# Second edge layer of a graph network: one landing awaited per scatter, and four buffers for sums and target indices

## The chip, the cores and the metric

The kernel runs on one core of a Trainium2 chip. The metric is the device time of one execution in microseconds (us). A core has five engines with a program of their own: TensorE (PE), VectorE (DVE), ScalarE (ACT), GpSimd (POOL) and SyncE (SP). Transfers that SP and POOL issue are carried out by the core's 16 DMA engines.

## The reference, cut to what matters

Four message-passing layers over 50,000 nodes and 50,000 edges, each followed by a residual sum and a layer norm. The change touches only the second:

```
gate = silu(edge_attr @ W1.T + b1) @ W2.T + b2
gate = gate + sum(emb[atom_z[src]] * (emb[atom_z[dst]] @ adaptW.T))
cw   = where(distances < 6, 0.5 * (cos(pi * distances / 6) + 1), 0)
mj   = node_mult[dst]
msg  = gate * h[dst] * (cw * mj)[:, None]
agg  = segment_sum(msg, src);  tot = segment_sum(mj, src)
x    = layernorm(h + agg / clip(tot, 1e-8))
```

Edges are sorted by `dst`, not by `src`. So `h[dst]` can be read from a few neighbouring blocks of nodes, but the sums over `src` go to any row of a table.

## The kernel before

**Tiles and groups.** 392 tiles of 128 edges are worked off in 49 iterations (`IT`) of 8 tiles, an iteration in two groups (`g` = 0, 1) of four tiles (`Q`). Below, a group is counted through: n = 2 it + g, 98 of them.

**One group, engine by engine.** PE transposes the edge attributes (`rows1`, L1218), multiplies by W1 (`hidden1`, L1224), selects the node rows with one-hot matrices (`select1`, L1240) and multiplies by W2 (`gates1`, L1250). DVE makes an equality matrix of the tile's sources (L1912), adds the parts of the selected rows (L1927, L1929), and forms the messages (L1931 to L1940, all in `messages1`). PE multiplies the equality matrix by the messages (`equal1`, L1258), so that every edge's row holds the sum over all edges of its tile with the same source. ACT copies these sums from PSUM to `osum` (`sums1`, L996). DVE works out the target rows into `idxs` (`targets1`, L1901 and L1902): one edge of each source keeps its row, the others go to a spare block. POOL scatters (`scatter`, L805): an indirect DMA per tile adds 128 rows of 50 numbers to a table in HBM. Tile k of every group goes to table k, one of four, and the tables are summed after the layer.

**One-hots and loads.** DVE also makes the one-hot matrices for the group after the next (`onehots1`, L1890), `w` per group: w is 2 in iterations 0 to 15, 3 in 16 to 33, 4 in 34 to 48. SP loads two iterations' worth of inputs, in two bursts per iteration: the node rows (L591, L592; their size grows with w) when `select1` has freed the slot, and the edges' rows (L578, L579, L585, L586) when DVE has counted semaphore `rs` up, behind L1933. `onehots1` and `rows1` wait for the second burst.

**What orders the scatters.** Two scatters into the same table must not be in flight together. Semaphore `sc[g * 4 + k]` counts the landings of table k in groups of parity g. Before a group POOL waits until the sums (`oc`) and targets (`sx`) are there and until all four tables have landed for the group before; then it issues four scatters. `osum` and `idxs` have two buffers, one per parity. So `sums1` and `targets1` of group n wait until all four scatters of group n-2 have landed. Behind `sums1` on ACT stand `gate1` (L976) and `high1` (L986, L987) of a later group, and PE's `gates1` waits for `gate1`. All engines follow an order written out by hand; `pairs1` unrolls two iterations per loop turn, with the first and last of each stretch of w peeled off, `turns` one.

Of the kernel before, what the change touches and what calls it, by code (L numbers as in the profile page):

```python
# [5 lines left out]
I32 = mybir.dt.int32  # L6
BF16 = mybir.dt.bfloat16
FP16 = mybir.dt.float16
ALU = mybir.AluOpType
# [5 lines left out]
H = 48  # L15
# [6 lines left out]
U = 8  # L22
IT = T // U
Q = 4
# [6 lines left out]
C1 = H + 2  # L31
# [14 lines left out]
CM = C1 + 1  # L46
# [56 lines left out]
def is_reg(v):  # L103
    return not isinstance(v, int)


def wait(eng, sem, v):

    if is_reg(v) or v > 0:
        eng.wait_ge(sem, v)  # L110


def turns(eng, n, body):

    body(0)
    with eng.Fori(1, n - 1) as i:
        body(i)
    body(n - 1)
# [9 lines left out]
def pairs1(eng, body):  # L128

    for it in range(2):  # L130
        body(it, it, SEL[0][2], SEL[0][2])
    for n, (a, b, w, _) in enumerate(SEL):
        last = b - b % 2
        with eng.Fori(max(a // 2, 1), last // 2 - 1) as q:
            body(q * 2, 0, w, w)
            body(q * 2 + 1, 1, w, w)
        after = SEL[n + 1][2] if n + 1 < len(SEL) else w
        body(last - 2, 0, w, w)
        body(last - 1, 1, w, after)
    body(IT - 1, 0, w, None)  # L140


class Layer1:
# [27 lines left out]
        return it * 16 + self.turns * 16  # L171

    def again(self, it):
        return self.gathered or is_reg(it) or it > 0

    def next(self, it, g):
        return (it, 1) if g == 0 else (it + 1, 0)
# [5 lines left out]
def inside(it):  # L183
    return is_reg(it) or 0 <= it < IT
# [11 lines left out]
def build(nc, x, src, dst, attr, ew, ew1, ntype, nvec, W1, b1, W2, b2, emb, adaptW, gamma, beta,  # L196
          L2W, L2b, L3W, L3b, L3g, L3be, out):
    ctx = ExitStack()
    with ctx:
        def sb(name, shape, dt=F32):  # L200
            return ctx.enter_context(nc.sbuf_tensor(name, shape, dt))
# [4 lines left out]
        def dram(name, shape, dt=F32):  # L206
            return nc.dram_tensor(name, shape, dt, kind="Internal").ap()
# [8 lines left out]
        aggs = [dram(f"agg{k}", (P * T + P, C1)) for k in range(TABLES)]  # L216
# [12 lines left out]
        ACC = sb("ACC", [P, TA * C0])  # L229
# [18 lines left out]
        trash, halfpi, epsc, valid = (pcol[:, a:a + 1] for a in (0, 2, 3, 4))  # L248
# [27 lines left out]
        idxs = sb("idxs", [P, 2, Q], I32)  # L276
# [29 lines left out]
        o = 0  # L306
# [18 lines left out]
        dtra = lcol  # L325
# [5 lines left out]
        attT = [ACC[0:2 * R, 600 + 256 * s:856 + 256 * s] for s in range(2)]  # L331
        hid = [ACC[0:2 * H + 1, 1112 + 256 * s:1368 + 256 * s] for s in range(2)]
        msg = [ACC[:, 1700 + 208 * s:1908 + 208 * s].rearrange("p (k c) -> p k c", k=Q) for s in range(2)]
        osum = [ACC[:, 2116 + 208 * s:2324 + 208 * s].rearrange("p (k c) -> p k c", k=Q) for s in range(2)]
        hsum = [ACC[:, 2540 + 192 * s:2732 + 192 * s].rearrange("p (k c) -> p k c", k=Q) for s in range(2)]
        usum = [ACC[:, 2930 + 132 * s:3062 + 132 * s].rearrange("p (k c) -> p k c", k=Q) for s in range(2)]
        pow2, thr = ACC[:, 3200:3201], ACC[:, 3201:3202]
# [6 lines left out]
        idf = [ACC[:, 5316 + 4 * g:5320 + 4 * g] for g in range(2)]  # L344
# [32 lines left out]
        psum = ctx.enter_context(nc.psum_tensor("psum", [P, 8, 512], F32))  # L377
# [45 lines left out]
        one = Layer1(sem)  # L423
        gen = Layer1(sem, one)
# [247 lines left out]
        def _(pool):  # L672
# [5 lines left out]
            def tick(v):  # L678
                if is_reg(v):
                    pool.sem_inc(s_tick)  # L680
# [113 lines left out]
            pool.memset(ACC[:, 5400:5400 + NBS * RS], 0.0).then_inc(s_acz, 1)  # L794
            pool.wait_ge(s_zero, 16 * TABLES * (IT + 1))

            def scatter(S, it, g):
                n = S.group(it, g)
                pool.wait_ge(S.oc, n * 1 + 1)
                pool.wait_ge(S.sx, n * 1 + 1)  # L800
                for k in range(Q):
                    wait(pool, S.sc[(1 - g) * Q + k], S.scattered(it) + 16 * g)
                tick(it)
                for k in range(Q):
                    pool.indirect_dma_start(aggs[k][:, :], bass.IndirectOffsetOnAxis(ap=idxs[:, g, k:k + 1], axis=0),  # L805
                                            osum[g][:, k, 0:C1], None, compute_op=ALU.add).then_inc(S.sc[g * Q + k], 16)

            def body1(it):
                scatter(one, it, 0)
                scatter(one, it, 1)  # L810
            turns(pool, IT, body1)

            def fetch1(it, g):
                n = it * 2 + g
                wait(pool, gen.ms, gen.group(it, g) - 1)
                wait(pool, gen.ga, n * (32 * Q))
                tick(it)
                pool.tensor_copy(idx[:, g, :], gdst[:, bass.ds(it * U + g * Q, Q)]).then_inc(gen.ix, 1)
                pool.wait_ge(gen.ix, n * 1 + 1)
                tick(it)  # L820
                for k in range(Q):
                    at = bass.IndirectOffsetOnAxis(ap=idx[:, g, k:k + 1], axis=0)
                    pool.indirect_dma_start(gath[g][:, k, :], None, tabh[:, :], at).then_inc(gen.ga, 16)
                    pool.indirect_dma_start(gatu[g][:, k, :], None, tabu[:, :], at).then_inc(gen.ga, 16)

            def general1(it):
                for g in range(2):
                    a = gen.next(it, g)
                    if inside(a[0]):
                        fetch1(*a)  # L830
                    scatter(gen, it, g)
            pool.wait_ge(s_flag, 4)
            more = pool.value_load(flag1[0:1, 0:1], min_val=0, max_val=T * P)
            with pool.If(more > 0):
                for k in range(U):
                    pool.wait_ge(one.sc[k], 16 * IT)
                for k in range(Q):
                    pool.wait_ge(s_ga[k], 16 * IT)
                    pool.wait_ge(s_ga[Q + k], 16 * IT)
                pool.wait_ge(s_gzd, 16 * TABLES * (IT + 1))  # L840
                fetch1(0, 0)
                turns(pool, IT, general1)


            for layer in range(1, 3):
# [16 lines left out]
        def _(act):  # L862
            def tick(v):
                if is_reg(v):
                    act.sem_inc(s_tick)
# [102 lines left out]
            def rows1(S, it, g):  # L968
                n = S.group(it, g)
                act.wait_ge(S.at, n * 1 + 1)  # L970
                act.copy(attT[g], psum[0:2 * R, g, 0:2 * P]).then_inc(S.ac, 1)
# [14 lines left out]
                act.copy(hsum[g].rearrange("p (b k) c -> p b k c", b=2), ps[:, :, :, 0:H]).then_inc(S.hs, 1)  # L986
                act.copy(usum[g].rearrange("p (b k) c -> p b k c", b=2), ps[:, :, :, RH:RH + GE + 1]).then_inc(S.hs, 1)  # L987

            def sums1(S, it, g):
                n = S.group(it, g)  # L990
                act.wait_ge(S.os, n * 1 + 1)
                if S.again(it):
                    for k in range(Q):
                        act.wait_ge(S.sc[g * Q + k], S.scattered(it))
                tick(it)
                act.copy(osum[g][:, :, 0:CM], psum[:, 2 + g, Q * H:Q * H + Q * CM].rearrange("p (k c) -> p k c", k=Q)).then_inc(S.oc, 1)  # L996

            def layer1(S):
                def body(it):
                    for g in range(2):  # L1000
                        a, b = S.next(it, g), S.prev(it, g)
                        if inside(a[0]):
                            rows1(S, *a)
                        if inside(b[0]):
                            sums1(S, *b)
                        if inside(a[0]):
                            gate1(S, *a)
                            high1(S, *a)
                rows1(S, 0, 0)
                gate1(S, 0, 0)  # L1010
                high1(S, 0, 0)
                turns(act, IT, body)
                sums1(S, IT - 1, 1)
            act.wait_ge(s_acz, 3)
            layer1(one)
            act.wait_ge(s_flag, 4)
# [75 lines left out]
        def _(pe):  # L1092
# [111 lines left out]
            def body0(it, w, _):  # L1204
                group0(it, 0, w)
                group0(it, 1, w)
# [179 lines left out]
        def _(dve):  # L1386
            own = Own(dve, s_dv)
            V = nc.vector

            def link(ins):  # L1390

                dve.wait_ge(s_dv, own.add(ins))
# [5 lines left out]
            def tick(v):  # L1398
                if is_reg(v):
                    dve.sem_inc(s_tick)  # L1400
# [490 lines left out]
                sync()  # L1891
                dve.sem_inc(S.oht)

            def targets1(S, it, g):
                n = S.group(it, g)
                dve.wait_ge(S.oc, n * 1 + 1)
                if S.again(it):
                    for k in range(Q):
                        dve.wait_ge(S.sc[g * Q + k], S.scattered(it))
                tick(it)  # L1900
                link(V.scalar_tensor_tensor(idf[g], osum[g][:, :, H + 2], thr, dtra[:, bass.ds(it * U + g * Q, Q)], ALU.is_lt, ALU.mult))  # L1901
                V.tensor_scalar(idxs[:, g, :], idf[g], trash, None, ALU.add).then_inc(S.sx, 1)  # L1902

            def messages1(S, it, g, s):
                n = S.group(it, g)
# [37 lines left out]
            def layer1(S):  # L1943
                def body(it, s, w, after):
                    own.renew()
                    for g in range(2):
                        messages1(S, it, g, s)
                        if after is not None:
                            onehots1(S, it + 1, g, after, 1 - s)
                        b = S.prev(it, g)  # L1950
                        if inside(b[0]):
                            targets1(S, *b)
                    own.renew()
                own.renew()
                onehots1(S, 0, 0, SEL[0][2], 0)
                onehots1(S, 0, 1, SEL[0][2], 0)
                pairs1(dve, body)
                targets1(S, IT - 1, 1)
                own.renew()
            layer1(one)  # L1960
            more = V.value_load(flag1[0:1, 0:1], min_val=0, max_val=T * P)
# [218 lines left out]
```

## Time and profile before

| | us |
|---|---|
| median of 3 runs (lowest, highest) | 4309.01 (4308.24, 4312.74) |
| the profiled execution: time, span | 4317.48, 4315.7 |
| second edge layer: first and last scatter start | 1098.2, 2166.8 |
| POOL busy in the whole span, in L805 | 1852.8, 611.3 |
| mean of one scatter on POOL | 1.559 |

Times in rows are counted from the start of the span. The idle time of an engine is put down to the instruction that released it last. "issue" means that nothing in the profile was waited for. "DMA to landing" counts from the start of the issuing instruction to the semaphore of the landed transfer. The DMA share is the mean busy share of the 16 DMA engines. In the rows on stretches the columns are PE, PEld (weight loads), DVE, ACT and POOL; PEclk is TensorE's granted clock as a share of 2.4 GHz.

### The profile page before, as it was taken

The numbers are of one execution on the slowest core, as the hardware profiler recorded it, in microseconds if no ns is written. First come the engines' busy times: TensorE is split into PE (matmuls) and PEld (weight loads), VectorE is DVE, ScalarE is ACT, GpSimd is POOL, SyncE is SP. The second block draws the span as 40 slices with busy tenths as digits, with TensorE's granted clock in tenths as the row PEclk, the third lists the DMA queues.
The fourth block names the chain that finished last, engine by engine and source line by source line (L and its number), as shares of the span: only waits on it lengthen the run. The fifth ranks groups of instructions, "written<-read, shape, count | busy, mean of one in ns | idle before, by whom it ended". The sixth has DMA issues, their size and how long they took to land. (4 is left out here: it accounts for less than half of the span.)

```text
span 4315.7 us, 65548 instructions
## 1 busy us (share of the span) xinstructions
PE 2195.2 (51%) x16733; PEld 1793.9 (42%) x16734; DVE 2524.2 (58%) x6636; ACT 665.1 (15%) x1414; POOL 1852.8 (43%) x1973
## 2 busy tenths in 40 slices
PE   3667999400554555666544423345566653345530
PEld 2457999400443444444422212334455542234310
DVE  5454554687544444454469994344577753445688
ACT  1300000354111111111112220000043320000031
POOL 1267776200455555555600007777500027777300
PEclk9755555555555555666666665555555555555765
DMA  4734443211545666666433321111100011111013
GB/s 119 238 98 119 119 112 91 63 57 68 109 80 89 106 106 106 110 110 113 67 127 145 145 93 27 29 28 29 21 36 36 36 36 29 29 28 29 12 32 57
DMA packets 549950, 332.75 MB, mean 77 GB/s; under 512 B 431336, under 2 KB 484375, under 8 KB 549880
## 3 DMA queue, kind: packets, MB, share of 16 engines
q1 hardware_dynamic: 455240, 276.22, 23.4%
q0 software_dynamic: 94080, 55.29, 10.6%
q8 instruction: 32, 0.52, 0.1%
q10 hardware_dynamic: 560, 0.40, 0.0%
q14 instruction: 38, 0.31, 0.0%
HBM read 195.40 MB, written 136.35 MB: 77 GB/s over the span
## 5 line engine op out<-in xcount | busy, mean ns | idle before, releaser
L713 POOL DMA_INDIRECT A<-tab,idx x1176 | 1137.9, 968 | 397.9 <-issue 286.7
L805 POOL DMA_INDIRECT agg<-ACC,idxs x392 | 611.3, 1559 | 487.1 <-DMA agg<-ACC,idxs 355.4
L1743 DVE TENSOR_TENSOR ACC<-ACC,psum 128x98 f32 (+5 forms) x1176 | 358.4, 305 | 698.3 <-PE psum L1317 381.0
L1317 PE MATMUL psum<-A,oneh 128*128 128x48 bf16 x6960 | 430.7, 213 | 309.2 <-DMA A<-tab,idx 272.1
L1200 PE MATMUL psum<-A 128*128 128x49 f32 x2320 | 522.5, 414 | 69.6 <-DVE A L1729 39.9
L1200 PEld LDWEIGHTS psum<-A 128*128 128x128 f32 x2320 | 505.6, 330 | 86.5 <-DVE A L1729 58.4
L1317 PEld LDWEIGHTS psum<-A,oneh 128*128 128x128 bf16 x6960 | 344.0, 114 | 352.3 <-issue 205.8
L703 POOL COPY idx<-gsrc 128x4 int32 (+1 forms) x294 | 60.2, 205 | 855.2 <-DMA tab<-A 431.4
L1314 PE MATMUL psum<-oneb,oneh 128*128 128x1 bf16 x1160 | 179.2, 174 | 319.6 <-DMA A<-tab,idx 221.2
L1250 PE MATMUL psum<-wsm,ACC 97*128 97x96 f32 x392 | 106.2, 423 | 435.6 <-ACT ACC L976 435.6
L1298 PE MATMUL psum<-ACC,ident 128*128 128x350 f32 x448 | 165.3, 536 | 241.2 <-DMA ACC<-agg 241.2
L1314 PEld LDWEIGHTS psum<-oneb,oneh 128*128 128x128 bf16 x1160 | 132.7, 114 | 362.5 <-issue 183.5
L1901 DVE SCALAR_TENSOR_TENSOR ACC<-ACC,cols 128x4 f32<-128x4 f32 x98 | 21.8, 223 | 446.4 <-ACT ACC L996 445.7
L1250 PEld LDWEIGHTS psum<-wsm,ACC 97*128 97x128 f32 x392 | 86.1, 306 | 471.4 <-issue 408.8
L1732 DVE TENSOR_SCALAR oneh<-iota,relc 128x256 bf16<-128x256 f16 (+2 forms) x784 | 208.4, 332 | 102.0 <-DVE ACC L1743 98.7
L1240 PE MATMUL psum<-ACC,oneh 128*128 x1168 | 245.9, 396 | 0.0
L1337 PE MATMUL psum<-bd,oneh 97*128 97x96 f32 (+1 forms) x784 | 183.3, 428 | 109.0 <-ACT oneh L1059 103.8
L1298 PEld LDWEIGHTS psum<-ACC,ident 128*128 128x128 f32 x448 | 100.1, 227 | 306.1 <-issue 215.7
L1337 PEld LDWEIGHTS psum<-bd,oneh 97*128 97x128 f32 (+1 forms) x784 | 171.0, 330 | 130.8 <-ACT oneh L1059 125.0
L1240 PEld LDWEIGHTS psum<-ACC,oneh 128*128 128x128 bf16 x1168 | 171.5, 147 | 89.9 <-issue 27.3
L1218 PE MATMUL psum<-ident,ACC 128*80 128x128 f32 x196 | 59.9, 407 | 285.6 <-DMA ACC<-srcemb 285.6
L1729 DVE TENSOR_SCALAR A<-iota,relc,wcol 128x256 f32<-128x256 f16 (+2 forms) x392 | 165.7, 484 | 53.6 <-DVE ACC L1743 53.4
(287 smaller groups left out, 3751.6 us busy)
## 6 DMA issues: line engine op xcount, KB each, us to landing
agg<-A SPq DMA_DIRECT2D x196, 200.0 KB
ACC<-agg SPq DMA_DIRECT2D x112, 350.0 KB, 5.3
A<-srcrow SPq DMA_DIRECT2D x49, 512.0 KB, 5.0
A<-tab,idx POOLq DMA_INDIRECT x1176, 2.5
tab<-ACC SPq DMA_DIRECT2D x49, 324.0 KB, 2.2
tabh<-oneh SPq DMA_DIRECT2D x28, 504.0 KB, 2.9
tab<-A SPq DMA_DIRECT2D x28, 504.0 KB, 2.9
tab<-A SPq DMA_DIRECT2D x49, 288.0 KB, 2.1
```

The lines of the kernel that those rows point to most:

```text
L713: pool.indirect_dma_start(to(g * Q + k), None, table[:, :], bass.IndirectOffsetOnAxis(ap=idx[:, g, k:k + 1], axis=0)).then_inc(s_ga[g * Q ...
L805: pool.indirect_dma_start(aggs[k][:, :], bass.IndirectOffsetOnAxis(ap=idxs[:, g, k:k + 1], axis=0), osum[g][:, k, 0:C1], None, compute_op= ...
L1200: mm = pe.matmul(psum[:, 2 * g + k // 2, at:at + C0], oneh0[:, g * Q + k, tile[w]], gat[:, g * Q + k, 0:C0], start=True, stop=True)
L1240: mm = pe.matmul(psum[:, 4 + 2 * g + k // 2, (k % 2) * (RS - 1):(k % 2 + 1) * (RS - 1)], oht[g][:, a, tile[k]], HBU[:, bass.ds(j + (s * NB ...
L1250: mm = pe.matmul(psum[:, 2 + g, a * 2 * H:(a + 1) * 2 * H], hid[g][:, tile[a]], W2BD, start=True, stop=True)
L1298: mm = pe.matmul(psum[:, 2 * s + h, 0:CH // 2 * C1], ident[:, :], aload[s][k][:, half], start=k == 0, stop=k == TABLES - 1)
L1314: pe.matmul(psum[:, 2 * g + k // 2, at + H:at + C0], oneh[:, g * Q + k, tile[w]], oneb[:, 0:1], start=True, stop=True)
L1317: mm = pe.matmul(psum[:, 2 * g + k // 2, at:at + H], oneh[:, g * Q + k, tile[w]], gatb[:, g * Q + k, b, :], start=b == 0, stop=b == PARTS - 1)
L1337: mm = pe.matmul(psum[:, bank, 2 * k * H:2 * (k + 1) * H], to[:, tile[k]], wgt, start=True, stop=True)
L1729: V.tensor_scalar(oneh0[:, g * Q + k, 0:W * P], iota[:, 0:W * P], relc[:, bass.ds(i, 1)], wcol[:, bass.ds(i, 1)], ALU.is_equal, ALU.mult). ...
L1732: V.tensor_scalar(oneh[:, g * Q + k, 0:W * P], iota[:, 0:W * P], relc[:, bass.ds(i, 1)], None, ALU.is_equal).then_inc(s_oh[layer], 1)
L1743: link(V.tensor_tensor(a, a, ps, ALU.add))
```

## The change

- POOL's `scatter` waits for table k's landing directly ahead of scatter k, and no longer for all four tables ahead of the first.
- `osum` has four buffers in place of two, and so have the target indices, which leave `idxs` for `tgt`. The buffer of group n is n mod 4.
- `sums1` and `targets1` therefore wait for the landings of group n-4: the count that they wait for is 16 lower.
- POOL's and ACT's loops over this layer go through `pairs1`, as DVE's and PE's did before, since the buffer's number must be known when the code is made.

```
     def again(self, it):
-        return self.gathered or is_reg(it) or it > 0
+        return self.gathered or is_reg(it) or it > 1
...
-        osum = [ACC[:, 2116 + 208 * s:2324 + 208 * s].rearrange("p (k c) -> p k c", k=Q) for s in range(2)]
+        osum = [ACC[:, 12500 + 208 * s:12708 + 208 * s].rearrange("p (k c) -> p k c", k=Q) for s in range(4)]
+        tgt = [ACC[:, 13340 + 4 * s:13344 + 4 * s].bitcast(I32) for s in range(4)]
...
-            def scatter(S, it, g):
+            def scatter(S, it, g, o):
                 n = S.group(it, g)
                 pool.wait_ge(S.oc, n * 1 + 1)
                 pool.wait_ge(S.sx, n * 1 + 1)
                 for k in range(Q):
                     wait(pool, S.sc[(1 - g) * Q + k], S.scattered(it) + 16 * g)
-                tick(it)
-                for k in range(Q):
-                    pool.indirect_dma_start(aggs[k][:, :], bass.IndirectOffsetOnAxis(ap=idxs[:, g, k:k + 1], axis=0),
-                                            osum[g][:, k, 0:C1], None, compute_op=ALU.add).then_inc(S.sc[g * Q + k], 16)
-
-            def body1(it):
-                scatter(one, it, 0)
-                scatter(one, it, 1)
-            turns(pool, IT, body1)
+                    tick(it)
+                    pool.indirect_dma_start(aggs[k][:, :], bass.IndirectOffsetOnAxis(ap=tgt[o][:, k:k + 1], axis=0),
+                                            osum[o][:, k, 0:C1], None, compute_op=ALU.add).then_inc(S.sc[g * Q + k], 16)
+
+            def body1(it, s, w, after):
+                scatter(one, it, 0, 2 * s)
+                scatter(one, it, 1, 2 * s + 1)
+            pairs1(pool, body1)
...
-            def sums1(S, it, g):
+            def sums1(S, it, g, o):
                 n = S.group(it, g)
                 act.wait_ge(S.os, n * 1 + 1)
                 if S.again(it):
                     for k in range(Q):
-                        act.wait_ge(S.sc[g * Q + k], S.scattered(it))
+                        act.wait_ge(S.sc[g * Q + k], S.scattered(it) - 16)
...
-            def targets1(S, it, g):
+            def targets1(S, it, g, o):
...
-                        dve.wait_ge(S.sc[g * Q + k], S.scattered(it))
+                        dve.wait_ge(S.sc[g * Q + k], S.scattered(it) - 16)
```

POOL's loop before, one turn for one iteration (two groups); `s_sc0` to `s_sc3` are the tables' landings of even groups, `s_sc4` to `s_sc7` those of odd ones, and waits stand at the instruction behind them:

```order
L110 REGISTER_ALU [waits s_sx,s_oc]
L805 DMA agg<-ACC,idxs 50304x50 [waits s_sc7,s_sc6,s_sc4,s_sc5]
L805 DMA agg<-ACC,idxs 50304x50 x3
L799 REGISTER_ALU
L110 REGISTER_ALU [waits s_sx,s_oc]
L805 DMA agg<-ACC,idxs 50304x50 [waits s_sc3,s_sc2,s_sc0,s_sc1]
L805 DMA agg<-ACC,idxs 50304x50 x3
L116 REGISTER_ALU
L116 COMPARE_AND_BRANCH
```

POOL's loop now, the first of the two iterations of a turn:

```order
L110 REGISTER_ALU [waits s_sx,s_oc]
L805 DMA agg<-ACC 50304x50 [waits s_sc4]
L805 DMA agg<-ACC 50304x50 [waits s_sc5]
L805 DMA agg<-ACC 50304x50 [waits s_sc6]
L805 DMA agg<-ACC 50304x50 [waits s_sc7]
L800 REGISTER_ALU
L110 REGISTER_ALU [waits s_sx,s_oc]
L805 DMA agg<-ACC 50304x50 [waits s_sc0]
L805 DMA agg<-ACC 50304x50 [waits s_sc1]
L805 DMA agg<-ACC 50304x50 [waits s_sc2]
L805 DMA agg<-ACC 50304x50 [waits s_sc3]
```

The four waits that stood at the first scatter of a group stand at one scatter each, the same eight semaphores in all; the number and order of the scatters is as before.

## Rows read from the trace of the kernel before

**Rows 1.** All scatters: line, engine, nanoseconds min/median/max, first and last start
```profile
L805 POOL DMA_INDIRECT agg<-ACC,idxs x392: 1555/1557/1694, 1098.2 to 2166.8; - x196
```

**Rows 2.** Waits, 1118 to 2117 us: us in total, times, longest
```profile
POOL agg L805 <- DMA agg<-ACC,idxs: 345.6, 89, 6.2
POOL agg L805 <- issue: 91.9, 274, 4.8
ACT ACC L996 <- DMA agg<-ACC,idxs: 754.7, 91, 11.1
DVE ACC L1901 <- ACT ACC L996: 422.7, 91, 7.1
PE psum L1250 <- ACT ACC L976: 427.4, 91, 7.7
```

**Rows 3.** Stretches of w = 2, 3, 4: length, busy us (count), PEclk, DMA share
```profile
1118.00:1400.00 282.00, 142.50 (x600) 112.75 (x600) 122.22 (x475) 35.77 (x125) 155.86 (x100) 0.50 0.51 85
1400.00:1810.00 410.00, 243.08 (x1064) 191.74 (x1064) 199.23 (x762) 54.75 (x190) 236.79 (x152) 0.58 0.65 106
1810.00:2117.00 307.00, 190.21 (x888) 150.24 (x889) 153.98 (x582) 40.35 (x140) 171.62 (x111) 0.63 0.66 109
```

**Rows 4.** Waits, 1810 to 2117 us (w = 4)
```profile
DVE ACC L1901 <- ACT ACC L996: 123.4, 28, 7.1
PE psum L1250 <- ACT ACC L976: 118.0, 28, 7.7
```

**Rows 5.** Timeline of POOL: start, us, instruction, idle before it and what ended it
```profile
1220.27 1.55 POOL L805 DMA_INDIRECT agg<-ACC,idxs  x1 [5.21 <-DMA agg<-ACC,idxs]
...
1225.85 1.56 POOL L805 DMA_INDIRECT agg<-ACC,idxs  x1 [0.30 <-issue]
1230.72 1.56 POOL L805 DMA_INDIRECT agg<-ACC,idxs  x1 [3.31 <-DMA agg<-ACC,idxs]
```

**Rows 6.** Timeline of POOL in the first layer: a gather behind three met waits
```profile
505.87 0.95 POOL L713 DMA_INDIRECT A<-tab,idx  x1 [0.31 <-issue]
```

**Rows 7.** Landings of scatters, 1118 to 1400 us (w = 2)
```profile
DMA to landing us min/median/max: 3.1/3.9/6.9
```

**Rows 8.** Landings of scatters, 1810 to 2117 us (w = 4)
```profile
DMA to landing us min/median/max: 3.1/3.2/7.8
```

**Rows 9.** Timeline of SP, w = 4: first and last load of the second burst
```profile
2029.57 0.34 SPq L578 DMA_DIRECT2D A<-relrow  x1
...
2031.20 0.44 SPq L586 DMA_DIRECT2D ACC<-srcemb  x1
```

**Rows 10.** DMA, 1118 to 1400 us (w = 2): last load, median us to landing
```profile
ACC<-srcemb SPq DMA_DIRECT2D x13, 128.0 KB, 5.6
```

**Rows 11.** DMA, 1810 to 2117 us (w = 4): KB each, median us to landing
```profile
ACC<-tabh SPq DMA_DIRECT2D x13, 720.0 KB
...
ACC<-tabu SPq DMA_DIRECT2D x13, 495.0 KB
...
ACC<-srcemb SPq DMA_DIRECT2D x13, 128.0 KB, 6.3
```

**Rows 12.** Timeline of DVE, w = 4: one-hots, targets, the row ahead of `rs`
```profile
2021.69 1.39 DVE L1890 TENSOR_SCALAR oneh<-A,pw 128x512 bf16<-128x512 f16 x4 [0.47 <-DVE ACC L1940]
2025.87 0.22 DVE L1901 SCALAR_TENSOR_TENSOR ACC<-ACC,cols 128x4 f32<-128x4 f32 x1 [2.79 <-ACT ACC L996]
...
2029.03 0.29 DVE L1933 TENSOR_REDUCE ACC<-ACC 128x4 f32<-128x128 f32 x1
```

**Rows 13.** Timeline, w = 4: POOL beside DVE's one-hots of Rows 12
```profile
2021.81 1.68 POOL L805 DMA_INDIRECT agg<-ACC,idxs  x1 [0.30 <-issue]
```

**Rows 14.** Chain that ended last, 2150 to 2180 us: start, us, what
```profile
2166.78 3.15 DMA agg<-ACC,idxs
...
2171.12 0.34 SPq L631
```

More of the change, by code:

```diff
@@ L824, in fetch1, with general1 @@
                     pool.indirect_dma_start(gatu[g][:, k, :], None, tabu[:, :], at).then_inc(gen.ga, 16)
-            def general1(it):
+            def general1(it, s, w, after):
                 for g in range(2):
@@ L830, in general1 @@
                         fetch1(*a)
-                    scatter(gen, it, g)
+                    scatter(gen, it, g, 2 * s + g)
             pool.wait_ge(s_flag, 4)
@@ L841, in _ @@
                 fetch1(0, 0)
-                turns(pool, IT, general1)
+                pairs1(pool, general1)
             for layer in range(1, 3):
@@ L993, in sums1, with body @@
                     for k in range(Q):
-                        act.wait_ge(S.sc[g * Q + k], S.scattered(it))
+                        act.wait_ge(S.sc[g * Q + k], S.scattered(it) - 16)
                 tick(it)
-                act.copy(osum[g][:, :, 0:CM], psum[:, 2 + g, Q * H:Q * H + Q * CM].rearrange("p (k c) -> p k c", k=Q)).then_inc(S.oc, 1)
+                act.copy(osum[o][:, :, 0:CM], psum[:, 2 + g, Q * H:Q * H + Q * CM].rearrange("p (k c) -> p k c", k=Q)).then_inc(S.oc, 1)
             def layer1(S):
-                def body(it):
+                def body(it, s, w, after):
                     for g in range(2):
                         a, b = S.next(it, g), S.prev(it, g)
+                        if after is None and g == 1:
+                            a = (IT, 0)
                         if inside(a[0]):
@@ L1004, in body @@
                         if inside(b[0]):
-                            sums1(S, *b)
+                            sums1(S, *b, 2 * s if g else 2 * (1 - s) + 1)
                         if inside(a[0]):
@@ L1011, in layer1 @@
                 high1(S, 0, 0)
-                turns(act, IT, body)
-                sums1(S, IT - 1, 1)
+                pairs1(act, body)
+                sums1(S, IT - 1, 1, 1)
             act.wait_ge(s_acz, 3)
@@ L1898, in targets1 @@
                     for k in range(Q):
-                        dve.wait_ge(S.sc[g * Q + k], S.scattered(it))
+                        dve.wait_ge(S.sc[g * Q + k], S.scattered(it) - 16)
                 tick(it)
-                link(V.scalar_tensor_tensor(idf[g], osum[g][:, :, H + 2], thr, dtra[:, bass.ds(it * U + g * Q, Q)], ALU.is_lt, ALU.mult))
-                V.tensor_scalar(idxs[:, g, :], idf[g], trash, None, ALU.add).then_inc(S.sx, 1)
+                link(V.scalar_tensor_tensor(idf[g], osum[o][:, :, H + 2], thr, dtra[:, bass.ds(it * U + g * Q, Q)], ALU.is_lt, ALU.mult))
+                V.tensor_scalar(tgt[o], idf[g], trash, None, ALU.add).then_inc(S.sx, 1)
             def messages1(S, it, g, s):
@@ L1951, in body @@
                         if inside(b[0]):
-                            targets1(S, *b)
+                            targets1(S, *b, 2 * s if g else 2 * (1 - s) + 1)
                     own.renew()
@@ L1957, in layer1 @@
                 pairs1(dve, body)
-                targets1(S, IT - 1, 1)
+                targets1(S, IT - 1, 1, 1)
                 own.renew()
```

## The prediction

> **What bounds the kernel now.** I read the views in this order. First the list of all scatters: where the layer starts and ends. Its 392 scatters start between 1098.2 and 2166.8 us [rows 1]; with one more step of 1.9 us the layer's scatters take 1070.5 us, 21.85 us for each of the 49 iterations. Second the chain that ended last: just behind the last scatter stand its landing and then SP's first load of the tables [rows 14]. Nothing of the next stage overlaps the layer, so a microsecond that the layer loses is lost by the kernel.
>
> Third, the waits, engine by engine, in 999 us of the layer [rows 2]. ACT waits 754.7 us for landings of scatters, and behind it DVE waits 422.7 us and PE 427.4 us, both for ACT. POOL waits 345.6 us for landings, and 91.9 us stand as "issue". No other wait of this size is there: everybody waits for landed scatters. In its busy time POOL does not lead: 155.86 of 282 us for w = 2, 171.62 of 307 for w = 4 [rows 3]. It is not full; it stands still.
>
> Fourth, why. The timeline shows a group of four scatters (each 1.56 us and 0.30 us behind the one before) and then a gap: 5.21 us ahead of one group, 3.31 ahead of the next [rows 5]. POOL issues four, stops until the last of the four has landed, and issues the next four. So the loop is issue plus landing, in series: 4 x 1.56 + 3 x 0.30 = 7.1 us and a gap of 3.3 or 5.2, 22.7 us for the two groups of that iteration.
>
> **The change part by part.**
>
> *The wait at each scatter (POOL).* Table k's scatter now needs the landing of the scatter four places earlier. Four steps last 4 x (1.557 + 0.30) = 7.43 us. A scatter that lands within 7.43 us of its start therefore costs POOL nothing. The median is 3.9 us for w = 2 and 3.2 for w = 4; the longest are 6.9 and 7.8 [rows 7, 8]. So by today's landings nearly the whole gap goes, and an iteration would take POOL 8 x 1.857 = 14.86 us.
>
> The added instructions are three separate waits per group in place of one place with four, and three more counts of a bookkeeping semaphore (`tick`, 4 in place of 1). Their price if met: a gather of the first layer that stands behind three met waits and a count starts 0.31 us after its forerunner, one without starts 0.30 after it [rows 5, 6]. At most 0.01 x 392 = 4 us, and I take zero. What is queued behind such a wait on POOL is only the following scatters; if one table is late, the three behind it wait too.
>
> *Four buffers (ACT, DVE).* `sums1` and `targets1` of group n now wait for landings of group n-4. With POOL issue-bound, those landed more than a group before, so ACT, and with it DVE and PE, may run up to three groups ahead of POOL. This part is what lets the first one work: with two buffers the sums of group n could be written only when group n-2 had landed in full. The copies and target rows themselves are the same instructions with other addresses: zero.
>
> *What is late next.* I take the waits away and see what is left of a group. For w = 4 it takes 307 / 27.75 = 11.06 us (111 scatters, four to a group) [rows 3]. DVE's wait is 123.4 / 27.75 = 4.45 of that, PE's 118.0 / 27.75 = 4.25 [rows 4]. So DVE needs 6.6 us and PE 6.8, against POOL's 7.43. The cover is thin, 0.6 us, but POOL stays last. Over the whole layer PE's 6.8 x 98 = 667 us is under POOL's 728.
>
> SP's loads are the second candidate. The edges' loads are released by DVE's `rs` and awaited by the one-hots. From `rs` (2029.32) to the last issue (2031.20) and its landing 6.3 us later pass 8.2 us; then come one-hots of 1.39 us and 3.45 us from targets to the next `rs`, with 0.5 us of gap [rows 9, 11, 12]. That is 13.5 us per iteration, under 14.86. It was hidden in 22 us before and is close to the bound now.
>
> *The DMA engines.* They are busy 0.51, 0.65 and 0.66 of the time in the three stretches [rows 3]. Per iteration that is 0.51 x 22.6 = 11.5 us, 0.65 x 21.6 = 14.0 and 0.66 x 22.1 = 14.6 (iteration times by 282 / 12.5, 410 / 19 and 307 / 13.875). Squeezed into 14.86 us they would be busy to 77, 94 and 98%. So landings will not stay as short as they are.
>
> How long they get I bound from both sides. Below: no stall at all, 14.86 us. Above, for one burst: a scatter whose issue ends just as SP's second burst starts, and which lands only with the burst's last load. That burst lasts 2031.20 - 2029.57 = 1.63 us plus 5.6 us of landing for w = 2, plus 6.3 for w = 4 [rows 9 to 11]. The scatter then lands 1.56 + 7.23 = 8.79 us after its start, 1.36 us later than the 7.43 that are free; for w = 4, 1.56 + 7.93 - 7.43 = 2.06 us. The row nearest to this is the gap of 5.21 us, which is a landing held up by exactly this burst, against 3.31 in the other group [rows 5]; so I take the upper end, once per iteration, w = 3 like w = 2. The first burst (720 + 495 = 1215 KB for w = 4 [rows 11]) could stall POOL a second time; I keep that for the range.
>
> The Trainium skill ("DMA: Bandwidth & Descriptors", Queues, rings and completion order) says that each DMA engine takes turns between the queues that have work, a packet at a time. By that rule scatters should slip through between the loads' packets and the stall would be nil, the lower end; the longest landings of 6.9 and 7.8 us [rows 7, 8] say that they do not slip through quickly here.
>
> *POOL beside a denser DVE.* A scatter that ran beside the one-hots took 1.68 us in place of 1.557 [rows 12, 13]. One per group is at most 0.12 x 98 = 12 us; it happens already in part, so I keep it for the range. The Trainium skill ("SBUF — State Buffer", Who interferes with whom) says that DVE in a two-port mode locks GpSimd out for the whole instruction, which over 1.39 us of one-hots per group would come, as an estimate, to some 100 us more; the 0.12 us measured beside just these instructions speaks against it.
>
> *Longer code.* POOL's and ACT's loops are peeled at three stretches. The longest "issue" wait of POOL in the layer is 4.8 us [rows 2]; one such more, 5 us. Bounds 0 and 3 x 4.8 = 14.
>
> **The sum.** 34 iterations x (14.86 + 1.36) + 15 x (14.86 + 2.06) + 5 = 551.5 + 253.8 + 5 = 810 us, against 1070.5: 260 us less. The profiled execution (4317.5 us) would come to 4057, and the median of 4309.0, which stands 8.5 us below it, to 4049.
>
> **The rivals.**
>
> *A. POOL's issue alone.* No stall: 49 x 14.86 = 728 us, 342 less: 3967. For it: today's landings all but fit into 7.43 us. Against it: DMA engines at 94 and 98%.
>
> *B. Both bursts stall, or the loads' loop binds.* A second stall per iteration of the same size: 34 x 17.58 + 15 x 18.98 + 5 + 12 = 899 us, 171 less: 4138. For it: four resources (POOL 14.9, DMA 14.6, PE 13.6, loads 13.5 us per iteration for w = 4) lie so close that each one's delays reach the others. Against it: three of four buffers can run ahead, which smooths this out.
>
> *C. Slower: scatters in lock-step with starved landings.* Where every scatter lands late, POOL waits at each one, and a group takes one landing from the start of a scatter, plus about 0.3 us. That beats today's 10.9 us per group (1070.5 / 98) only up to a landing of 10.6 us. Over that point the kernel gets slower: at a landing of 11.5 us, 98 x 0.9 = 88 us, 4397. For it: more transfers in less time. Against it: the longest landing of all today is 7.8 us, beside the full burst of w = 4, and the loads slow down with POOL, since they wait for the same loop.
>
> *D. The change does not do what it says.* POOL would find the sums missing, since ACT's waits hide another one of the same length: 4309. Against it: behind ACT's wait stands nothing but landings [rows 2], and those are two groups older now.
>
> **How the numbers follow.** Forecast (stalls about as summed, 4005 to 4085) 0.53; A 0.18; B (4085 to 4150) 0.21; C 0.04; D and other ways to no change 0.04. The predicted time is the forecast's, 4049. The range takes in part of A and most of B: 3980 to 4135. About 0.2%, 8.6 us, is what a measurement of this kernel can tell from no change; faster by more 0.93, within 0.03, slower by more 0.04.
>
> **What would show it.** Right: POOL's wait for landings in the layer falls from 346 us to some 50 to 80, ACT's wait at the sums changes from landings to PE or goes, and POOL is busy to nine tenths there; iterations take about 16.2 us for w = 2 and 3 and 16.9 for w = 4. The end of the layer moves from 2168 to about 1908 us, and all later stages keep their lengths. A is right if there are gaps of 0.3 us only. B is right if DVE waits for loads at its one-hots or PE at `rows1`, or if landings have a median over 6 us. The forecast is wrong in its base if scatters take longer than 1.6 us on POOL, or if the waits at `oc` and `sx` hold POOL up.

## Result and profile after

The changed kernel takes 3984.1 us (median of 4 runs, 3983.1 to 3985.8), the kernel before 4310.9 in the same comparison: a ratio of 0.924, 95% interval 0.9225 to 0.9257, 327 us less. Forecast were 4049 us, with a range of 3980 to 4135. The way was right, the gain was a quarter larger than forecast, and the time lies near rival A (3967), POOL's issue alone.

All scatters of the changed kernel, with what ended POOL's idle time ahead of them (us, times):

```profile
L805 POOL DMA_INDIRECT agg<-ACC x392: 1554/1556/1738, 1097.8 to 1839.9; - x196
its engine sat idle before it (us, times) until:
  issue: 128.0, 327
  DMA agg<-ACC: 22.9, 44
  DVE ACC L1904: 5.8, 19
  ACT ACC L996: 0.6, 2
```

From first to last start the layer takes 742.1 us in place of 1068.6 [rows 1]: 326.5 us less, the whole gain. POOL's wait for landings was 345.6 us in 999 us of the layer [rows 2]; it is 22.9 in the whole of it. Ahead of every scatter POOL stands still for at least 0.30 us, 118 us for 392, whatever these rows name as the cause. So of the 22.9 us for landings 44 x 0.30 = 13.2 us are this spacing, and only 9.7 us are waits beyond it; the cases of DVE (L1904, the second line of `targets1`) and ACT are spacing alone. The row "issue" also holds 27.7 us ahead of the layer's first scatter.

The chain that ended last, 1820 to 1850 us (start, us, what), continues as before [rows 14], 327 us earlier:

```profile
1839.87 3.08 DMA agg<-ACC
...
1844.13 0.34 SPq L632
```

The three stretches of w = 2, 3, 4 (columns as in [rows 3]); the scatters, eight to an iteration, are the count behind POOL's time:

```profile
1113.20:1323.80 210.60, 161.91 (x719) 128.21 (x717) 146.15 (x568) 44.96 (x146) 175.57 (x112) 0.56 0.77 135
1338.90:1597.10 258.20, 183.74 (x968) 149.50 (x968) 175.72 (x685) 50.85 (x170) 212.81 (x137) 0.71 0.86 152
1612.80:1804.50 191.70, 149.31 (x810) 118.51 (x809) 138.51 (x533) 36.69 (x124) 156.61 (x100) 0.70 0.85 147
```

An iteration takes 210.6 / 14 = 15.04 us, 258.2 / 17 = 15.19 (136 scatters and the start of the next) and 191.7 / 12.5 = 15.34, in place of 22.6, 21.6 and 22.1. POOL's issue alone is 14.86. The DMA engines are busy to 0.77, 0.86 and 0.85.

The waits in 1110 to 1800 us (us in total, times, longest) show what became of [rows 2]:

```profile
POOL agg L805 <- issue: 92.1, 299, 0.6
POOL agg L805 <- DMA agg<-ACC: 22.9, 44, 1.5
...
ACT ACC L996 <- DMA agg<-ACC: 384.5, 83, 7.6
...
DVE ACC L1903 <- ACT ACC L996: 65.2, 34, 4.8
...
DVE oneh L1892 <- DMA ACC<-srcemb: 7.4, 8, 2.2
...
PE psum L1252 <- ACT ACC L976: 162.1, 53, 6.0
PE psum L1220 <- DMA ACC<-srcemb: 7.9, 4, 3.3
```

ACT still waits for landings, half as long as before. It now runs up to three groups ahead of POOL, and stops where its fourth buffer is not yet free. POOL waits for ACT twice, and only the usual 0.30 us, so ACT's wait paces it to POOL and costs nothing. Waits for the loads are 15 us in all. No "issue" wait of POOL is longer than 0.6 us.

One of the few waits that are left, in the timeline of POOL:

```profile
1530.27 1.56 POOL L805 DMA_INDIRECT agg<-ACC  x1 [0.30 <-issue]
...
1535.85 1.56 POOL L805 DMA_INDIRECT agg<-ACC  x1 [0.30 <-issue]
1538.84 1.67 POOL L805 DMA_INDIRECT agg<-ACC  x1 [1.43 <-DMA agg<-ACC]
```

The scatters of 1530.27 and 1538.84 are four places apart and go to the same table. The second starts 8.57 us after the first in place of 7.43, since the first lands late.

### The profile page after: what moved, and what is told of

The parts are those of the page before. It is cut to its first block, busy times and chain, and to the rows that moved or that the text cites. A ratio compares the mean times of both kernels' runs of the same rounds, so it can differ in the third digit from the quotient of the medians.

```text
span 3983.1 us, 65447 instructions
## 1 busy us (share of the span) xinstructions
PE 2121.1 (53%) x16733; PEld 1739.5 (44%) x16734; DVE 2520.0 (63%) x6636; ACT 671.2 (17%) x1414; POOL 1853.8 (47%) x1973
## 4 chain that ended last, share of the span: by engine, by line
DVE 17%; issue 16%; DMA 10%; ACT 4%; POOL 3%; PE 1%; POOLq 1%; DVEq 1%; ACTq 0%; SPq 0%
DMA A<-tab,idx 10%; POOL A L714 3%; DVE A L1794 2%; DVE A L1791 2%; DVE A L1785 1%; DVE A L1802 1%; DVE X L1802 1%; POOL idx L704 1%; PE psum L1367 1%; DVE A L2068 1%; ACT A L949 1%; DVE A L2051 1%; ACT A L1057 1%; ACT A L1064 1%; ACT X L1073 1%
## 5 line engine op out<-in xcount | busy, mean ns | idle before, releaser
L805 POOL DMA_INDIRECT agg<-ACC x392 | 614.0, 1566 | 157.3 <-issue 128.0
L1242 PE MATMUL psum<-ACC,oneh 128*128 x1168 | 221.7, 360 | 1.0 <-issue 0.2
L1242 PEld LDWEIGHTS psum<-ACC,oneh 128*128 128x128 bf16 x1168 | 152.6, 131 | 84.0 <-issue 30.0
L1252 PE MATMUL psum<-wsm,ACC 97*128 97x96 f32 x392 | 94.1, 386 | 162.1 <-ACT ACC L976 162.1
L1220 PEld LDWEIGHTS psum<-ident,ACC 128*80 128x80 f32 x196 | 33.3, 189 | 294.0 <-issue 291.3
```

The lines of the kernel that those rows point to most:

```text
L1242: mm = pe.matmul(psum[:, 4 + 2 * g + k // 2, (k % 2) * (RS - 1):(k % 2 + 1) * (RS - 1)], oht[g][:, a, tile[k]], HBU[:, bass.ds(j + (s * NB ...
L1252: mm = pe.matmul(psum[:, 2 + g, a * 2 * H:(a + 1) * 2 * H], hid[g][:, tile[a]], W2BD, start=True, stop=True)
```

## Experiments

Layer times below are from the first to the last scatter's start; 742.1 us is the changed kernel's. Kernels without an interval were measured once, so a few microseconds between them say nothing. The kernel before took 4310.9 us beside the changed one, and 4315.6, 4320.6 and 4313.1 us beside the runs below; so of two kernels the layer times are the safer comparison.

### The waits alone

```
                 n = S.group(it, g)
+                o = g                  (scatter, sums1, targets1)
...
-                        act.wait_ge(S.sc[g * Q + k], S.scattered(it) - 16)
+                        act.wait_ge(S.sc[g * Q + k], S.scattered(it))
...
-                        dve.wait_ge(S.sc[g * Q + k], S.scattered(it) - 16)
+                        dve.wait_ge(S.sc[g * Q + k], S.scattered(it))
```

> The wait at each scatter alone, sums and target indices again with two buffers. Theory of the prediction (four buffers let the per-table waits work): the sums of group n may be written only when group n-2 has landed in full, so POOL finds them late at most groups, and at least a third of the gain is missing: 4090 us or more. Rival (one group's issue, 7.4 us, is longer than landing plus copy plus targets, about 1.5 to 5 us plus 1.3): the sums are there in time, 3985 to 4010 us, POOL's wait for ACT or DVE at the scatter under 20 us in total.

3983.2 us, ratio to before 0.923, interval 0.922 to 0.925: the same as the whole change. All scatters, and how long landings take:

```profile
L806 POOL DMA_INDIRECT agg<-ACC x392: 1554/1556/1742, 1097.7 to 1837.8; - x196
...
  DMA agg<-ACC: 17.7, 43
  DVE ACC L1907: 9.8, 30
...
DMA to landing us min/median/max: 3.1/5.1/7.1
```

The prediction's sentence that the four buffers let the waits work falls. With two buffers the sums of group n are written when group n-2 has landed; POOL then still issues group n-1 for 7.4 us. In the row above a scatter lands at most 7.1 us after its start, 5.5 after its end; copy and targets follow. Of the 9.8 us that POOL waits for the targets 30 x 0.30 = 9.0 are the usual spacing. This run is also the first to show landings under the new load: their median rose from 3.2 to 3.9 [rows 7, 8] to 5.1 us.

The 7.1 us are not the longest landing of all. Such a row counts only the scatters of those semaphores of which the trace has every landing record: three quarters in the kernel before, here 147 of 392. POOL's longest wait for a landing is 1.5 us in this run, as in the changed kernel, so some landings come later than the row says.

### The buffers alone

```
                 for k in range(Q):
                     wait(pool, S.sc[(1 - g) * Q + k], S.scattered(it) + 16 * g)
-                    tick(it)
+                tick(it)
+                for k in range(Q):
```

> Four buffers alone, POOL again waits for all four tables ahead of a group's first scatter. Theory (issue plus landing in series): ACT, DVE and PE run ahead, but POOL's gap of 2.5 to 5.2 us per group stays: 4290 to 4320 us, POOL's wait for landings 300 to 360 us. Rival (the gap was partly the copy and the targets behind the landing): 4200 to 4260 us.

4307.2 us, ratio 0.998, interval 0.997 to 0.999: some 8 us. POOL waits for landings nearly as before (355.4 us, 93 times, in the same view of the kernel before):

```profile
L806 POOL DMA_INDIRECT agg<-ACC x392: 1554/1556/1741, 1099.2 to 2161.7; - x196
...
  DMA agg<-ACC: 315.6, 86
```

So issue plus landing in series was the cause, and the place of the wait is the whole gain.

### The kernel before with a lighter burst

```
+                first = S.gathered or (not is_reg(it) and it < 2)
...
-                if not S.gathered:
+                if first and not S.gathered:
                     sp.dma_start(relv[s], ...)
                 sp.dma_start(dsrc[s], ...)
+                if not first:
+                    return
```

The positions, attributes and embeddings of the first two iterations are used in all later ones.

> The kernel before, with the second burst of loads reduced to the sources (512 of 1056 KB): edge positions, attributes and embeddings are loaded for the first two iterations only, later ones reuse them. Theory (the long gap of 4.5 to 6 us in every second group is a landing held up by that burst): it shrinks to about the short one, 2.5 to 4 us; 49 times 1 to 2 us less, 4210 to 4260 us. Rival (the long gap has another cause): within 10 us of 4310.

4214.0 us against 4315.6 of the kernel before beside it, 101.6 us less. POOL's wait and the landings, then the starts of two groups in its timeline:

```profile
  DMA agg<-ACC,idxs: 250.7, 93
...
DMA to landing us min/median/max: 3.0/3.2/4.9
```

```profile
1199.99 1.55 POOL L811 DMA_INDIRECT agg<-ACC,idxs  x1 [3.27 <-DMA agg<-ACC,idxs]
...
1209.57 1.55 POOL L811 DMA_INDIRECT agg<-ACC,idxs  x1 [2.44 <-DMA agg<-ACC,idxs]
```

The wait for landings was 355 us in the profile of before and is 251: 105 us, the whole difference. The short gap stays at 3.3 us, the long one of every second group falls from 5.2 [rows 5] to 2.4: it was a landing behind that burst, as the prediction read it.

### The changed kernel with the lighter burst

The same edit on the changed kernel.

> The changed kernel with the same reduced burst. If what is left of POOL's waits for landings (22.9 us) and of scatters longer than 1.56 us comes from the loads, the layer falls from 744 to 728 to 735 us, 3968 to 3976 us in all. If the remainder is POOL's own, 3984 within 3 us.

3975.0 us, 9 less. The layer takes 731.2 us in place of 742.1, 10.9 less. All scatters, then POOL's waits for landings (us, times, longest):

```profile
L811 POOL DMA_INDIRECT agg<-ACC x392: 1556/1556/1737, 1098.2 to 1829.4; - x196
```

```profile
POOL agg L811 <- DMA agg<-ACC: 8.2, 27, 0.3
```

The same part of the burst that cost the kernel before 102 us costs the changed one about 10. No wait for a landing is longer than the usual 0.30 us: POOL is at its issue.

### The changed kernel with a heavier burst

```
+        spare = [ACC[:, 14000 + 1024 * s:15024 + 1024 * s] for s in range(2)]
...
+                    sp.dma_start(spare[s], srcrow[bass.ds(it * (U * P), U * P)].partition_broadcast(P)).then_inc(S.al[s], 16)
                 sp.dma_start(dsrc[s], ...)
```

> The changed kernel with a second load of the sources into a spare place in every second burst: 1568 in place of 1056 KB. Theory of the prediction (a scatter that meets the burst's start lands with its last load): the burst is 1.3 to 2 us longer, POOL waits that much more in each of 49 iterations, 60 to 100 us, and the wait stands as POOL's wait for landings. Rival (scatters take turns with the loads, so the loads carry the lengthening): POOL's wait for landings stays under 45 us; the time rises by under 40 us, or, if more, with DVE's or PE's waits for loads.

4010.7 us, 27 more; the layer 761.9, 20 more. POOL's waits for landings (us, times, longest), then DVE's and PE's waits for loads (1110 to 1760 us):

```profile
POOL agg L807 <- DMA agg<-ACC: 43.6, 62, 3.2
```

```profile
DVE oneh L1894 <- DMA ACC<-srcemb: 42.1, 31, 4.8
...
PE psum L1222 <- DMA ACC<-srcemb: 27.9, 8, 4.9
```

POOL's row of landings is 20.7 us longer, 15.3 of it beyond the spacing; the layer grew by 20, and the prediction's rule gives 60 to 100. The loads get late too: the waits for them grew from 15 to 70 us, most of it under POOL's cover, as POOL's waits for DVE and ACT are 8.7 us in all.

One burst shows which scatter is held up (POOL's scatters and SP's first and last load, then the landings of the scatters of 1195.23 and 1197.09):

```profile
1195.23 1.56 POOL L807 DMA_INDIRECT agg<-ACC  x1 [0.30 <-issue]
...
1196.96 0.35 SPq L580 DMA_DIRECT2D A<-relrow  x1
...
1197.09 1.56 POOL L807 DMA_INDIRECT agg<-ACC  x1 [0.30 <-issue]
...
1199.05 1.32 SPq L589 DMA_DIRECT2D ACC<-srcemb  x1
...
1205.47 1.55 POOL L807 DMA_INDIRECT agg<-ACC  x1 [1.24 <-DMA agg<-ACC]
```

```profile
DMA to landing us min/median/max: 3.4/3.4/3.4
...
DMA to landing us min/median/max: 7.6/7.6/7.6
```

The issue of the first scatter ends 0.17 us ahead of the burst, and it lands 3.4 us after its start, before the last load is issued. The second starts 0.13 us behind the burst's first load and lands after 7.6 us. The next scatter into its table starts at 1205.47, 8.4 us after it and so 0.8 us after the landing. By this pair, as an estimate, only 7.43 - 0.8 = 6.6 us from start to landing are free. In the run of the waits alone it is the same at the burst of 1467.83 us: the scatter whose issue ends 0.37 us ahead of it lands after 5.3 us, the one that starts with it after 7.1, and the next scatter of that table starts 0.8 us behind the landing.

Without the 0.30 us of spacing POOL waits nothing, 9.7 and 25.0 us for landings with bursts of 512, 1056 and 1568 KB. So the stall grows with the burst, but it is not the burst's whole length once per iteration.

### A stricter wait: three and two places back

```
                     wait(pool, S.sc[(1 - g) * Q + k], S.scattered(it) + 16 * g)
+                    if k + 4 - 3 < Q:
+                        wait(pool, S.sc[(1 - g) * Q + k + 4 - 3], S.scattered(it) + 16 * g)
+                    else:
+                        wait(pool, S.sc[g * Q + k - 3], S.scattered(it) + 16)
```

The second run has 2 in place of 3.

> The changed kernel with a stricter wait: a scatter also waits for the landing of the scatter three places earlier, not only four. Free time from start to landing is then 5.57 us in place of 7.43. If the landings (median 4 to 5, longest about 7 us) decide alone, perhaps a quarter of the scatters wait up to 1.5 us, and waits of neighbours overlap: 30 to 70 us more, 4015 to 4055. If landings have room to spare: under 10 us more.

4059.9 us; POOL's waits for landings, and their number:

```profile
  DMA agg<-ACC: 80.0, 85
```

> The changed kernel with a still stricter wait: a scatter also waits for the landing of the scatter two places earlier; free time from start to landing 3.71 us. If free time against landing decides (22.9 us of waits at four places, 80 at three, median landing 3 to 5 us), most scatters wait now: 200 us of waits or more, 4150 to 4250 us. If only the landings inside the loads' bursts matter, which three places already met, it stays under 4110.

4225.9 us; POOL's waits:

```profile
  issue: 213.0, 309
  DMA agg<-ACC: 177.4, 80
```

Free time of 7.43, 5.57 and 3.71 us gives 3984, 4060 and 4226 us. At three places the price was a little over what was expected, at two within it, though the named waits there are below it and part of the rest stands as "issue". Four places are enough for nearly all landings; with one place fewer 76 of the 327 us are lost again (the layer takes 816.9 us in place of 742.1).

### One scatter less, and scatters that only write

```
-                for k in range(Q):
+                for k in range(Q - 1):      (scatter, sums1, targets1, and the waits behind the layer)
```

> The changed kernel without the scatter of every group's fourth tile (its messages are left out of the sums): POOL's issue is 5.6 us per group in place of 7.4. Theory (POOL's issue is the bound, the next one close behind at 6.6 to 6.8 us per group of DVE and PE and 13.5 us per iteration of the loads' loop): the layer falls from 744 to 660 to 700 us, 3900 to 3940 in all. Rival (the DMA engines, busy to 0.85, are the real bound): they lose the scatters' eighth of work with it, the layer goes to 640 to 660, or nothing moves, if the loads alone bind: 3975 or more.

3915.7 us; the layer takes 669.3:

```profile
L807 POOL DMA_INDIRECT agg<-ACC x294: 1554/1556/1737, 1100.6 to 1769.9; - x147
...
  DMA agg<-ACC: 56.6, 48
  DVE ACC L1907: 56.2, 33
  ACT ACC L999: 21.0, 20
```

```
-                                            osum[o][:, k, 0:C1], None, compute_op=ALU.add).then_inc(S.sc[g * Q + k], 16)
+                                            osum[o][:, k, 0:C1], None).then_inc(S.sc[g * Q + k], 16)
```

> The changed kernel with scatters that overwrite rows in place of adding (the sums of the layer are then wrong). If POOL's 1.56 us per scatter belong to the adding, they fall towards the gather's 0.95 us, the issue to 5 us per group, and the next bound decides as without the fourth scatter: 3900 to 3940 us. If they belong to the scattering, nothing moves: 3980 to 3990 us.

3912.8 us; the layer takes 667.1:

```profile
L805 POOL DMA_INDIRECT agg<-ACC x392: 963/969/1137, 1099.9 to 1767.0; - x196
...
  DVE ACC L1904: 105.2, 50
  ACT ACC L996: 65.2, 37
```

Two different ways to take issue time from POOL end at the same layer, 6.8 us per group. With plain scatters POOL then waits for DVE and ACT. With three scatters it waits as long for landings as for DVE (56.6 and 56.2 us); there three steps leave only 5.57 us between two uses of a table. In the stretch of w = 4 the DMA engines are busy to 0.94 in the first run and 0.84 in the second, so their share is not what decides. POOL was the bound before these edits. The next one lies in what feeds POOL: DVE, PE, ACT and the loads, for which PE waits 32.3 and 40.4 us here against 7.9 in the changed kernel. Which of them binds is not shown.

No run points to a kernel that beats the changed one and still adds all messages; the waits alone equal it.

## Why the prediction was right or wrong, step by step

**What bounds the kernel before: right.** Landings in series with issue; shown by the two halves of the change run apart, 0.923 and 0.998.

**POOL's issue as the new bound, 14.86 us per iteration: right.** Measured are 15.04 to 15.34. The three added waits and counts cost nothing that can be seen: the gap between scatters is still 0.30 us.

**One stall per iteration, 1.36 or 2.06 us, 77 us in all: the step that failed.** The prediction let a scatter whose issue ends as a burst starts land with the burst's last load, 8.8 or 9.5 us after its start. In the burst shown with the heavier load just this scatter lands after 3.4 us, though that burst is longer. The one held up is the one that is issued together with the burst, so its 1.56 us of issue do not come on top of the burst's length. The gap of 5.2 us in [rows 5] was rightly put down to the burst (the lighter one shows it), but the two scatters issued beside it there land 6.9 and 5.9 us after their starts, not 8.8. On the other side the sum counted 7.43 us as free where some 6.6 are: it left out the 0.8 us from a landing to the next scatter's start.

What is left is that only the longest landings reach beyond the free time. The longest wait, 1.5 us, is 1.2 beyond the spacing and near the 1.36 of the sum; but in total the waits for landings come to 9.7 us beyond the spacing, in place of 77. The layer, with its last step, is 16 us above the 728 of POOL's issue: these 9.7, 3.7 of scatters longer than 1.557 us, and small gaps named "issue". In the prediction's own rows the maxima of 6.9 and 7.8 us stood beside the free time; they were the better bound.

The rule of the Trainium skill that the prediction weighed ("DMA: Bandwidth & Descriptors", Queues, rings and completion order), by which a DMA engine takes turns between its queues, would have given 3967 us as the prediction applied it. The trace agrees in part. In 2.4 us of a burst in the changed kernel (1672 to 1674.4 us) both queues move packets (packets, MB, share of 16 engines):

```profile
q1 hardware_dynamic: 733, 0.71, 90.7%
q0 software_dynamic: 141, 0.03, 15.5%
```

In 2.6 us of a burst of the kernel before (2008.4 to 2011 us) the scatters' queue (q0) moves none, though POOL issues one there (first the packets, then the issues with KB and us to landing):

```profile
q1 hardware_dynamic: 123, 0.33, 96.6%
...
ACC<-srcemb SPq DMA_DIRECT2D x1, 128.0 KB, 6.8
agg<-ACC,idxs POOLq DMA_INDIRECT x1, 6.8
```

So a scatter issued during a burst can be held up for some microseconds, and one issued just ahead of it need not be. What decides when the scatters' queue gets a turn was not tried and stays open.

**Four buffers as the part that lets the first one work: wrong.** The waits alone reach the same time. The prediction did not do the sum: landing (at most 5.5 us behind the scatter's end in the row of that run) against the 7.4 us in which POOL issues the group between. It changed no term of the sum, and no number.

**What is late next, 6.6 to 6.8 us per group: the number was right, its cause is not shown.** Both runs that relieve POOL end at 6.8. But PE's 6.8 was read at a granted clock of 0.63 [rows 3], and PE has 0.72 and 0.73 in these runs and waits there for loads and for DVE; so part of the match can be luck. In the changed kernel the loads' loop, put at 13.5 us per iteration, did not bind: waits for loads are 15 us.

**DMA engines busy to 77, 94 and 98%: the first measured at 77, the others too high.** They are at 86 and 85%: busy time per iteration fell from 14.0 and 14.6 us to 13.1 and 13.0. The prediction took it as fixed; why the same transfers kept the engines busy for less time is not shown.

**POOL beside a denser DVE, up to 12 us: 2.7 us.** All scatters together take POOL 614.0 us against 611.3 before; none is longer than 1.738 us.

**Longer code, 5 us: nothing to see.** POOL's longest "issue" wait inside the layer is 0.6 us.

**What would show it.** POOL's waits for landings were put at 50 to 80 us and are 22.9, 9.7 without the spacing; the end of the layer at 1908 us and is 1841. "Busy to nine tenths" for POOL was a slip against the prediction's own numbers: 1.557 of 1.857 us is 0.84, and it is 0.82 to 0.83 in the three stretches.

**The chances.** Most of the chance for a faster kernel was well placed; the split was not. Rival A had 0.18 and is 17 us from the result, the forecast had 0.53 and is 65 us away. The measured time lies only 4 us inside the lower end of the range.

## What to carry to other kernels

Where an engine issues a group of transfers and then waits for all of them, put each wait at the transfer that needs it, and compare the time between two uses of one resource (steps times issue) with the longest landing in the trace and the time from a landing to the next start (0.8 us here). Ahead of that, look whether the row of landings counts all transfers, and take the usual spacing out of a row of waits before it is called a stall. Before buffers are added, do the same sum for the step that refills them; here two were enough. A neighbour's wait that only paces it to the bound, as ACT's 385 us here, is no cost.

## What the runs showed of the hardware that was not expected

An accumulating scatter of 128 rows holds POOL for 1.556 us, the same scatter that only writes for 0.969, close to a gather's 0.95 [rows 6]. The adding costs the issuing engine 0.59 us each, 230 us of POOL over the layer's 392.

TensorE's granted clock rose without any change to its work: from 0.50, 0.58 and 0.63 [rows 3] to 0.56, 0.71 and 0.70 of 2.4 GHz, while its idle stretches between groups shrank with the waits. Its busy time in the whole span fell from 2195.2 to 2121.1 us with the same 16,733 instructions. POOL is the bound of this layer, so no run shows a gain from those 74 us.
